# The first twenty microseconds of a fused four-layer kernel: tiles' statistics, order of loads and the split of the attention's weights

### What does this kernel compute?

```python
def _layernorm(x, axis=-1, eps=1e-05):
    m = jnp.mean(x, axis=axis, keepdims=True)
    v = jnp.var(x, axis=axis, keepdims=True)
    return (x - m) / jnp.sqrt(v + eps)

# first layer: linear attention, 16 heads, 16 features each, values 64 wide
q = (hidden_states @ Wq.T).reshape(b, l, N_HEADS, FEAT).transpose(0, 2, 1, 3)
k = (hidden_states @ Wk.T)...          # the same shape
v = (hidden_states @ Wv.T)...          # 16 heads of 64
qf, kf = taylor_exp(q), taylor_exp(k)  # 1, x / sqrt(sqrt(f)), all products / sqrt(2 f)
# per chunk of 128 rows: causal scores inside it, a running state S, z before it
attn = einsum(qi, ki) * mask
num = attn @ vi + qi @ S;  den = attn.sum(-1) + qi @ z
yi = num / (den + EPS);  S = S + ki.T @ vi;  z = z + ki.sum
return y @ Wo.T

x = x + _L0_attn_ref(_layernorm(x), Wq, Wk, Wv, Wo)
x = x + _L0_ffn_ref(_layernorm(x), ...)    # products of numbers rounded to FP4 in blocks of 16
x = x + _L1_attn_ref(_layernorm(x), ...)   # a state space layer, scanned over the sequence
x = x + _L1_ffn_ref(_layernorm(x), ...)    # softmax attention, then two experts of eight
```

### What was edited?

Statistics, variances and inverses are taken of tiles 0 to 3 first (`FIRST` = 4) and of tiles 4 to 7 (`SECOND` = 8) between the split of the values' weights and turn -3; their root stands on ScalarE ahead of tile 1's high part, their inverses on VectorE behind the `norm` of turn -2. x is loaded in pieces of 2, 2, 4, 8, 8 and 8 tiles; behind the first two come Wq, Wk, the two halves of Wv, the counts, two more pieces of x, Wo and the rest of x. The values' weights are copied and subtracted in two halves by columns, and each half of the values' product waits for its own. Wo has a buffer of its own; ScalarE copies it in two halves in turn 0, ahead of the two moves of tile 3's values, and POOL subtracts both; the projection waits for these.

```diff
-    PIECES = [0, 4, 8, 16, 24, NT]
+    PIECES = [0, 2, 4, 8, 16, 24, NT]
     arrived = [st.sem(f"arrived{c}") for c in range(len(PIECES) - 1)]
...
-    FIRST, TURNS = 8, 3
-    PER_TURN = (NT - FIRST) // TURNS
+    FIRST, SECOND, TURNS = 4, 8, 3
+    PER_TURN = (NT - SECOND) // TURNS
     NV = V0 // BLK
...
         yT = Halves(st, "yT", [P, KY, P])
+        raw_o = st.sb("raw_o", [P, KY, D])
         ring = st.ps("ring", [P, 3, BLK])
...
         jn = st.ps("jn", [P, BLK])
-        qk_in, v_in, o_in, count_in = (st.sem(n + "_in") for n in ("qk", "v", "o", "count"))
+        qk_in, o_in, count_in = (st.sem(n + "_in") for n in ("qk", "o", "count"))
+        v_in = [st.sem(f"v_in{c}") for c in range(NV)]
         weights_read = st.sem("weights_read")
         q_copied = st.sem("q_copied")
-        w_high, w_rest, w_differ = st.sem("w_high"), st.sem("w_rest"), st.sem("w_differ")
+        w_high, w_rest, w_differ, o_rest = (st.sem(n) for n in ("w_high", "w_rest", "w_differ", "o_rest"))
         x_rest, q_rest, k_rest, y_rest = (st.sem(n + "_rest") for n in ("x", "q", "k", "y"))
...
+        every = slice(None)
+        v_halves = [slice(c * BLK, (c + 1) * BLK) for c in range(NV)]
         raw_qk = qaT[1][:, 0:KD * 2 * D // P, :].rearrange("p (k c) t -> p k (c t)", k=KD)
-        raw_v, raw_o = (t[:, :, :].rearrange("p (k c) t -> p k (c t)", k=k) for t, k in ((ka[0], KD), (qaT[0], KY)))
-        weights = ((wqk, raw_qk, qk_in, 2 * 16), (wv, raw_v, v_in, 16), (wo, raw_o, o_in, 16))
+        raw_v = ka[0][:, :, :].rearrange("p (k c) t -> p k (c t)", k=KD)
+        weights = ((wqk, raw_qk, (every, every, every), qk_in, 2 * 16),
+                   *((wv, raw_v, (every, every, some), v_in[c], 16) for c, some in enumerate(v_halves)),
+                   *((wo, raw_o, (every, slice(k, k + KY // 2), every), o_in, 16) for k in (0, KY // 2)))
         def load_weights(sp):
-            sp.dma_start(count[:, :], a["count"]).then_inc(count_in, 16)
             by_rows = lambda v: a[v].rearrange("(k p) n -> p k n", p=P)
...
                 sp.dma_start(raw_qk[:, :, n * D:n * D + D], by_rows(v)).then_inc(qk_in, 16)
-            sp.dma_start(raw_v, by_rows("Wv0T")).then_inc(v_in, 16)
-            sp.dma_start(raw_o, by_rows("Wo0T")).then_inc(o_in, 16)
+            for c, some in enumerate(v_halves):
+                sp.dma_start(raw_v[:, :, some], by_rows("Wv0T")[:, :, some]).then_inc(v_in[c], 16)
+            sp.dma_start(count[:, :], a["count"]).then_inc(count_in, 16)
+
+        def load_output_weight(sp):
+            sp.dma_start(raw_o[:, :, :], a["Wo0T"].rearrange("(k p) n -> p k n", p=P)).then_inc(o_in, 16)
+
+        def high_of_weight(act, n):
+            w, raw, some, arrived, count_of = weights[n]
+            act.wait_ge(arrived, count_of)
+            act.activation(w.high[some], raw[some], ACT.Copy).then_inc(w_high, 1)
+
+        def rest_of_weight(eng, n, done):
+            w, raw, some = weights[n][0:3]
+            eng.wait_ge(w_high, n + 1)
+            eng.tensor_tensor(w.rest[some], raw[some], w.high[some].bitcast(F32), ALU.subtract
+                              ).then_inc(done, 1)
...
         first_variances, first_roots, first_inverses = layer_stats(g, st, 0, FIRST)
-        other_variances, other_roots, other_inverses = layer_stats(g, st, FIRST, NT)
+        second_variances, second_roots, second_inverses = layer_stats(g, st, FIRST, SECOND)
+        other_variances, other_roots, other_inverses = layer_stats(g, st, SECOND, NT)
         transfers, scale_piece, round_piece, normalize_and_finish = quantize_weights(a, st, quantized)
...
                 load_weights(sp)
-                load(sp, FIRST, NT)
+                load(sp, FIRST, 2 * SECOND)
+                load_output_weight(sp)
+                load(sp, 2 * SECOND, NT)
                 transfers(sp)
...
                 make_constants(pool)
+                rest_of_weight(pool, 3, o_rest)
+                rest_of_weight(pool, 4, o_rest)
                 normalize_and_finish(pool)
...
                 first_inverses(dve)
-
-                def rest_of_weight(n):
-                    w, raw = weights[n][0:2]
-                    dve.wait_ge(w_high, n + 1)
-                    dve.tensor_tensor(w.rest[:, :, :], raw, w.high[:, :, :].bitcast(F32), ALU.subtract
-                                      ).then_inc(w_rest, 1)
...
                 norm(0)
-                rest_of_weight(0)
+                rest_of_weight(dve, 0, w_rest)
                 rest_of_x(0)
                 norm(1)
-                rest_of_weight(1)
-                rest_of_weight(2)
+                rest_of_weight(dve, 1, w_rest)
+                rest_of_weight(dve, 2, w_rest)
+                statistics(dve, FIRST, SECOND)
+                dve.wait_ge(six_done, SECOND)
+                second_variances(dve)
                 dve.wait_ge(const_done, NCONST)
...
                             step(i + lag, *part)
+                        if i == -2 and step is norm:
+                            second_inverses(dve)
                         if i >= 0 and step is norm:
...
                             if i < TURNS:
-                                statistics(dve, FIRST + i * PER_TURN, FIRST + (i + 1) * PER_TURN)
+                                statistics(dve, SECOND + i * PER_TURN, SECOND + (i + 1) * PER_TURN)
                             if i == TURNS - 1:
...
                       "qk": lambda n, part: queries_keys(n), "v": values, "yT": turned_y}
+                high_of_weight(act, 0)
+                turned_x(0)
+                high_of_weight(act, 1)
+                high_of_weight(act, 2)
                 act.wait_ge(count_in, 16)
                 act.activation(differ[:, :], count[:, PAIR_MASK + PAIR:], ACT.Copy).then_inc(w_differ, 1)
-                for w, raw, arrived, count_of in weights:
-                    act.wait_ge(arrived, count_of)
-                    act.activation(w.high[:, :, :], raw, ACT.Copy).then_inc(w_high, 1)
-                    if w is wqk:
-                        turned_x(0)
                 act.wait_ge(const_done, NCONST)
                 for kind, n, part in ORDER:
+                    if (kind, n, part) == ("xT", 1, 0):
+                        second_roots(act)
+                    if (kind, n, part) == ("v", 3, 0):
+                        high_of_weight(act, 3)
+                    if (kind, n, part) == ("v", 3, 1):
+                        high_of_weight(act, 4)
                     if (kind, n, part) == ("yT", TURNS - 1, 0):
...
                     to = bank("v", n, c)
-                    pe.wait_ge(w_rest, 2)
+                    pe.wait_ge(w_rest, 2 + c)
                     pe.wait_ge(x_rest, n + 1)
...
                     to = bank("p", n, 0)
-                    pe.wait_ge(w_rest, 3)
+                    pe.wait_ge(o_rest, 2)
                     pe.wait_ge(y_rest, NY * n + NY)
...
                         half, r, b = k // G, k % G // PAIR, k % PAIR
```

### What did one profiled run look like?

How to read it: one execution, slowest core, us unless ns; L and a number is a source line. 1 busy time by engine, 2 the same in 40 slices (tenths; PEclk the granted TensorE clock), 3 DMA queues, 4 the chain that set the end, 5 groups by cost and what they waited for, 6 DMA issues and landing times. The chain is left out here.

```text
span 1687.0 us, 42285 instructions; the slowest of 8 cores (1681.0 to 1687.0 us)
## 1 busy us (share of the span) xinstructions
PE 1579.2 (94%) x17830; PEld 1177.5 (70%) x17830; DVE 1323.4 (78%) x2171; ACT 969.9 (57%) x1394; POOL 388.0 (23%) x307
## 2 busy tenths in 40 slices
PE   5999999999999999789999889999788999999987
PEld 3788888888888888679999767777763444444433
DVE  5888888888887777568888647778677999999937
ACT  5544444444444444368776556664652777877772
POOL 1000000000000000069998456645100000000101
PEclk9999999999999999889999999999895999999999
DMA  5000000000000000210000000000244333334000
GB/s 167 2 2 15 15 13 15 15 13 14 15 11 2 3 2 3 69 39 1 2 1 1 23 1 1 1 1 1 83 175 65 55 61 61 61 61 64 2 2 13
DMA packets 33707, 48.50 MB, mean 29 GB/s; under 512 B 6968, under 2 KB 25152, under 8 KB 32064
## 3 DMA queue, kind: packets, MB, share of 16 engines
q1 hardware_dynamic: 33520, 45.80, 12.1%
...
## 5 line engine op out<-in xcount | busy, mean ns | idle before, releaser
L2231 DVE TENSOR_REDUCE soft_pm<-soft_ring 128x1 f32<-128x1024 f32 x256 | 310.4, 1223 | 28.4 <-PE soft_ring L2295 22.5
L2217 ACT ACTIVATE x_X<-soft_ring 128x1024 f32<-128x1024 f32 x256 | 261.9, 1024 | 99.9 <-PE soft_ring L2305 97.2
L569 ACT ACTIVATE tay_qaT<-tay_ring 128x512 f32<-128x512 f32 x128 | 69.6, 596 | 178.6 <-PE tay_ring L661 178.5
L2332 PE MATMUL soft_acc<-x_X,x_V 128*32 128x256 f32 x2048 | 164.7, 394 | 1.7 <-ACT x_X L2217 0.8
L579 ACT ACTIVATE tay_pk<-tay_sc 128x1024 f32<-128x1024 f32 x64 | 65.6, 1025 | 88.7 <-PE tay_ob L112 88.4
L2305 PE MATMUL soft_ring<-soft_q,soft_k 50*128 50x512 f32 x384 | 96.0, 496 | 0.0
L811 POOL TENSOR_TENSOR tay_piece<-tay_piece,tay_inv 128x256 f32<-128x256 f32 (+1 forms) x18 | 11.0, 610 | 364.0 <-DVE tay_inv L807 364.0
L2295 PE MATMUL soft_ring<-soft_k,soft_q 48*128 48x512 f32 x384 | 88.8, 461 | 1.9 <-DVE soft_pm L2231 1.9
L2332 PEld LDWEIGHTS soft_acc<-x_X,x_V 128*32 128x32 f32 x2048 | 40.5, 108 | 67.7 <-issue 60.4
L112 PEld LDWEIGHTS tay_jn<-tay_vt,tay_ka 128*64 128x64 f32 x1984 | 65.5, 137 | 22.3 <-issue 18.3
L112 PE MATMUL tay_jn<-tay_vt,tay_ka 128*64 128x65 f32 x1984 | 78.3, 226 | 2.0 <-DVE tay_S L466 2.0
...
## 6 DMA issues: line engine op xcount, KB each, us to landing
...
x_X<-in_x SPq DMA_DIRECT2D x3, 1024.0 KB, 15.8
...
x_we<-in_We SPq DMA_DIRECT2D x8, 256.0 KB
```

Of the source, the lines that this page charges most:

```text
L569: act.activation(own[:, :, r * PAIR:r * PAIR + PAIR, :], ring[:, BANK["a", n, part], :].rearrange("p (j c t) -> p j c t", j=2, t=P), ACT.S ...
L2217: act.activation(pk[:, t % 2, 2 * half:2 * half + 2, :], ring[:, SLOT["sc", t, half], :, :], ACT.Exp).then_inc(exp_done, 1)
L2231: dve.tensor_reduce(pm[h % 2][:, qt, kb:kb + 1], ring[:, SLOT["max", h, qt, kb], :, :], axis=AX.XY, op=ALU.max).then_inc(max_done, 1)
L2332: last = pe.matmul(acc[h % 2][CG * j:CG * j + CG, QUERIES[part]], g.V[:, tile, h, :], pk[:, t % 2, j, QUERIES[part]], start=s == 0 and par ...
```

### How fast was the old version?

| | us |
|---|---|
| median of three runs | 1746.9 |
| the three runs | 1757.33, 1746.9, 1687.93 |
| the profiled execution | 1688.84 |
| its span, slowest core | 1687.0 |
| TensorE busy | 1579.2 (94%) |
| VectorE busy | 1323.4 (78%) |
| ScalarE busy | 969.9 (57%) |
| GpSimd busy | 388.0 (23%) |

### What was predicted before the run?

The attention stage was taken as bound by TensorE once filled, so time gained in the fill stays. 4.9 + 0.15 - 0.24 - 1.2 = 3.6 us, from 1688.84 to 1685.2; the 8-in-10 range was 1678 to 1755, the likeliest case's 1679 to 1691.

### Did it help?

The edit hardly moved the run time (-0.16%).

The changed kernel takes 1686.49 us (median of 14 runs, lowest 1683.73), the kernel before 1689.53 beside it (14 runs, lowest 1687.02). In both a few runs lie 57 to 151 us above these medians, in a disturbed state, and are left out of the ratio. The ratio is 0.9984, 95% interval [0.9976, 0.9992]: 2.7 us sooner, 1.3 to 4.0. That is less than 2%, so the verdict is "same", and yet it is a gain. The forecast was 1685.2, a gain of 3.6.

The account below looks back on a forecast made before the run.

Parts of the forecast that it names:

- First product, 14.4: TensorE's first product, behind x's statistics and Wk's landing at 11.5: 2.7 us sooner, ends 0.3 and 3.9.
- No hole ahead of values: TensorE's 2.2 us wait ahead of tile 0's values goes entirely, since the weights' halves are ready in time.
- x's third piece at 17.8, keys at 22.0: x's piece for tiles 4 to 7 lands at 17.8; tile 0's keys are turned at 22.0 instead of 26.93.
- 4.9 us, which holds the gains above: Gain at the turning of tile 0's keys, including the first product's and the values' gains, which end in the same instruction.
- 0.15: Tile 1's first product no longer waits 0.38 us for the rest of x: worth some 0.15 us.
- VectorE's 21.5 and TensorE's 22.1: Tile 0's keys: VectorE lets them be turned at 21.5; TensorE ends tile 0's products at 22.1 at the lower clock.
- the 2.7 and the 2.2: Gains at the start: first product 2.7 us sooner, and the 2.2 us hole ahead of tile 0's values gone.
- Contention, -1.2, ends 0 and 2.4: Tile 0's turn: POOL's subtractions delay VectorE's operations with both inputs in SBUF, and so TensorE, by 1.2 us.
- The rival with two blocks: POOL blocks VectorE's queries' rest and last products, 2.37 us each: 4.7 in place of 1.2, time 1688.7; chance 0.12.
- ScalarE's overhang, -0.24: Tile 0's turn: ScalarE's second output-weights copy, 1.04 us, exceeds its 0.80 us idle time, costing 0.24 us.
- My rival: TensorE's lower clock level returns at the wait before tile 0's keys, through tile 1's products: 3.5 us, 1688.7; chance 0.08.
- Four tiles' statistics, 2.9 us: VectorE's statistics of the first four tiles end at 9.2 instead of 12.11, x being in two pieces: 2.9 us sooner.

Follow-up runs that it names:

- run 9: Changed kernel with the values' weights whole again (one transfer, copy and subtraction); keys of tile 0 turned at 22.29 us, against 20.43 and 19.98 in the changed kernel.
- Run 10: Kernel before with only the values' weights in halves; keys of tile 0 2.2 us sooner, of which 1.2 stand at the first product already.
- Run 1: Changed kernel with POOL writing zeros in place of its two subtractions; step from tile 3 to 4 17.56 us, one run 1703.57 against a median of 1697.17.
- run 2: Changed kernel with POOL's two subtractions cut into eight of 128x256; step from tile 3 to 4 18.85 us, TensorE waits 1.70.
- run 3: Changed kernel with the first half of the output weights subtracted on VectorE and copied earlier, POOL keeping the second; ratio 0.998 [0.9949, 1.0012] to the kernel before.
- run 4: Changed kernel with the output weights' first half on VectorE and both copies earlier, POOL subtracting the second half earlier; ratio 0.9986 [0.9955, 1.0016].
- run 6's second version: Changed kernel with two products that nobody reads in TensorE's wait ahead of tile 4's transposes; one run 1692.49 us (before 1695.55).
- Run 6: Changed kernel with unread products filling TensorE's wait ahead of tile 4's transposes: eight took 1711.73 us, two 1692.49, one run each.
- run 7: Kernel before with x's first 512 KB in two pieces, nothing else; one run 1687.72 us (before 1695.55), keys 0.5 sooner.
- run 8: Changed kernel with x's first 512 KB in one piece again; first product 12.64 us and keys 19.94, against 12.88 and 20.43.

### Why the prediction held, and which of its steps did not

The time, its range and the verdict held: 3.6 us forecast, 2.7 measured (1.3 to 4.0). That the sum came out so near is luck: the gain at the start was larger than forecast by 1.3 us (6.4 at tile 3), the loss in tile 0's turn larger by 0.7 (2.14 for 1.44), and the lower level cost some cores up to 1.5 us that the sum didn't have.

- **First product, 14.4.** Measured 12.88 (12.07 to 13.55 over cores). Mis-sized by 1.5 us, still inside its ends: the end of 3.9 for the gain was the right one (16.65 - 12.88 = 3.8). The first piece of x, 256 KB, was in VectorE's hands at 4.54 to 5.20 us, where I had 8.48; and Wk's copy, which the first product waited for, began at 9.3 to 10.8, where I had its landing at 11.5.
- **No hole ahead of values.** Right, and the second copy and rest came in time.
- **x's third piece at 17.8, keys at 22.0.** The piece was in use at 16.1 to 17.6. I had kept the lower level through tile 0's 18 products and named 20 "if it rises sooner"; it rose at 16.5 on core 0, and TensorE was through at 19.1. Of VectorE's way 3.35 us were right: 17.44 to 20.77 on that core. It waited for x for 1.50 us there, up to 1.97 on others, where I had said less than 1, because it was ready earlier.
- **"4.9 us, which holds the gains above".** Mis-sized. The keys came 6.1 us sooner (26.56 to 20.43) and tile 3's transposes 6.4, with 4.9 + 0.15 forecast: both dates that the 22.0 was taken from, VectorE's 21.5 and TensorE's 22.1, came sooner. The 4.9 is the sum of the 2.7 and the 2.2, so it holds the halves in full, and run 9 agrees: without them TensorE is the later one and 1.9 to 2.3 us go. In the expectation of run 9 I read the same sentence as if the halves were worth little behind VectorE's date, and that missed. Run 10 is no proof of 2.2 in the old order, only of some 1.5. What Wk's place, four tiles' statistics and the output weights' rest bring one by one, no run shows.
- **Contention, -1.2, ends 0 and 2.4.** Mechanism right, size wrong: 2.14 (steps of 19.70 for 17.56). I had scaled the one stretched row by the length of POOL's operation. The right reading was the wait to its end: POOL began at 49.40, VectorE's pair at 49.52, and the pair lost 2.13 of the 2.33 that were left. Run 1 shows it by taking POOL's work away, runs 2 to 4 by moving and cutting it. The rule that my prediction quoted from the Trainium skill (SBUF — State Buffer, "SBUF: two separate sides") was the better guide to the size of one block: 2.13 of 2.33 agree with it. The rival with two blocks didn't occur: the first block had delayed last products until the second subtraction was over. What I held against that rival, 2.0 us of slack behind the queries' rest, was wrong as an argument. That slack is TensorE's, ahead of the scores; on VectorE the next operations follow at once, and the delay goes on to yT's rest, for which TensorE waits.
- **ScalarE's overhang, -0.24.** Not seen: run 1 has both copies and the old step of 17.56.
- **The lower level.** My rival had it behind the wait for keys; there it didn't come in the change's two runs (it did on one core of run 6's second version, at 22.5 us). It came behind the wait in tile 0's turn, on three cores of eight, 1.3 to 1.5 us each. That term wasn't in my sum. Run 6 ties it to the hole.
- **Four tiles' statistics, 2.9 us.** They ended at 6.1 to 7.3 us, where I had 9.2. Splitting x, to which I gave nothing, is worth 0.5 at the keys alone (run 7) and nothing in the change (run 8): from there on the first product waits for Wk.

From 4.1 us at tile 5 (median core) and 3.2 (latest core, tile 31) the whole keeps 2.7, inside its interval.

**What stays open:** which cores take the lower level behind a hole of 2.36 us. Three did in both runs of the change, five and eight in runs 8 and 9 with the same hole, three in run 2 with one of 1.70, three in run 3 and five in run 4 with one of 2.42. Nor do I know why one core loses several microseconds in later stages.
